# Interleaving the two column halves of a row tile's product, for three of four tiles, in a graph attention layer

### What does this kernel compute?

```python
# x (32, 512, 1024) f32, adj (32, 512, 512) 0 or 1, W (1, 1024, 1024), a: 16 heads of 2 x 64
Wh = x @ W                                   # (32, 512, 1024), seen as 16 heads of 64
e = leaky_relu(Wh . a[:64] + Wh . a[64:])    # one score for each row and head
att = softmax(where(adj == 0, NEG_INF, e))   # over the columns of adj
h = (att * adj) @ Wh                         # all of a row's kept columns share one coefficient
out = layernorm(x + elu(h))                  # over the 1024 columns
```

### What was edited?

For tiles 0, 1 and 2 of each batch (in the very first batch only tiles 1 and 2) both halves of the tile are made together: at each of the 8 blocks of the contraction the matmuls of half 0 and half 1 alternate, three for each half. Both banks of the tile must be free before it starts, and both are complete at its end. The number of matmuls and their operands are the same. Tile 3 stays as it was, half 0 and then half 1. Nothing changes on the other engines.

```diff
+            def wh_pair(q, s, t, before):
+                n = 8 * q + 4 * s + t
+                banks = [units[:, (C * t + c) % R, :] for c in range(C)]
+                for c in range(C):
+                    u = C * t + c
+                    if u >= R:
+
+                        pe.wait_ge(prod_done, 16 * q + 8 * s + u - R + 1)
+                    elif before > 0:
+
+                        pe.wait_ge(v_done, 16 * q + 8 * s - R + u + 1)
+                for k in range(K):
+                    if k % KC == 0:
+
+                        pe.wait_ge(xT_lo_done, 2 * n + k // KC + 1)
+                    for c in range(C):
+                        pe.matmul(banks[c], xT_hi[:, t % 2, k, :], w_hi[:, k, cols(c)], start=(k == 0), stop=False)
+                    for c in range(C):
+                        pe.matmul(banks[c], xT_hi[:, t % 2, k, :], w_lo[:, k, cols(c)], start=False, stop=False)
+                    for c in range(C):
+                        mm = pe.matmul(banks[c], xT_lo[:, t % 2, k, :], w_hi[:, k, cols(c)],
+                                       start=False, stop=(k == K - 1))
+                        if k == K - 1:
+                            mm.then_inc(wh_summed, 1)
+
...
             def batch(q, s, before, more, run):
                 for t in range(T):
-                    wh_unit(q, s, t, 0, before, run)
+                    together = t < T - 1 and (before > 0 or t > 0)
+                    if together:
+                        wh_pair(q, s, t, before)
+                    else:
+                        wh_unit(q, s, t, 0, before, run)
                     if t < T - 1 and pe_turns_x(run, before, t + 1):
                         turn_x(q, s, t + 1, before)
                     if run == 1:
                         turn_adj(q, s, t, before)
-                    wh_unit(q, s, t, 1, before, run)
+                    if not together:
+                        wh_unit(q, s, t, 1, before, run)
```

### Where does the old version spend its time?

One profiled execution on the slowest core, in us unless ns is written; L12 is line 12 of the kernel. 1 busy time (PEld: TensorE's weight loads), 2 busy tenths in 40 slices (PEclk: granted clock), 3 DMA queues, 4 the chain that ended last, 5 costly groups with the idle time before them and its releaser, 6 DMA issues.

```text
span 1972.2 us, 27306 instructions
## 1 busy us (share of the span) xinstructions
PE 1895.2 (96%) x8208; PEld 1538.2 (78%) x8208; DVE 1616.3 (82%) x2799; ACT 1173.0 (59%) x1583; POOL 646.1 (33%) x650
## 2 busy tenths in 40 slices
PE   8999999999999999999999999999999999999993
PEld 7877787777877778877778877778777788777782
DVE  6878887888888888878888888888888888888875
ACT  6555665566655566655666655666655666555653
POOL 0232332333333233333334333333332343333343
PEclk9999999999999999999999999999999999999996
DMA  7454544445444545444454445454444554445531
GB/s 222 112 123 141 140 120 120 120 141 138 130 124 122 140 134 138 130 120 120 141 138 132 131 122 134 141 138 120 130 119 134 141 137 127 120 130 141 139 97 55
DMA packets 389488, 256.28 MB, mean 130 GB/s; under 512 B 338128, under 2 KB 338128, under 8 KB 389328
## 3 DMA queue, kind: packets, MB, share of 16 engines
q1 hardware_dynamic: 389456, 255.91, 47.0%
HBM read 105.91 MB, written 67.11 MB: 88 GB/s over the span
## 4 chain that ended last, share of the span: by engine, by line
PE 35%; DVE 21%; DMA 11%; issue 11%; POOL 10%; ACT 8%; SPq 3%; DVEq 1%; ACTq 0%; POOLq 0%
PE units L445 20%; PE units L469 15%; DMA turning<-turning 9%; ACT turning L527 5%; POOL rstd L355 4%; DVE xT_lo L665 4%; DVE wh_lo L688 3%; DVE prod L693 3%; POOL var_eps L352 3%; ACT wh_hi L575 2%; DMA x_sb<-in_x 2%; DVE seen L711 2%; SPq L245 2%; DVE stats L815 2%; POOL shift L361 1%
## 5 line engine op out<-in xcount | busy, mean ns | idle before, releaser
L445 PE MATMUL units<-w_hi,xT_hi 128*128 128x512 f32 x2048 | 798.3, 390 | 2.1 <-DVE w_lo L909 2.1
L445 PE MATMUL units<-w_hi,xT_lo 128*128 128x512 f32 x2048 | 798.2, 390 | 0.0
L445 PE MATMUL units<-w_lo,xT_hi 128*128 128x512 f32 x2048 | 798.2, 390 | 0.0
L445 PEld LDWEIGHTS units<-w_hi,xT_hi 128*128 128x128 f32 x2048 | 385.1, 188 | 82.8 <-DVE xT_lo L665 2.5
L445 PEld LDWEIGHTS units<-w_hi,xT_lo 128*128 128x128 f32 x2048 | 385.0, 188 | 80.7
L445 PEld LDWEIGHTS units<-w_lo,xT_hi 128*128 128x128 f32 x2048 | 385.1, 188 | 80.4
L469 PE MATMUL units<-wh_hi,adjT 128*128 128x512 f32 x1024 | 411.7, 402 | 36.7 <-DVE v_sb L796 20.9
L345 POOL TENSOR_TENSOR x_sb<-p_sb,x_sb 128x1024 f32<-128x1024 f32 x127 | 329.7, 2596 | 311.0 <-DVE p_sb L805 310.6
L469 PE MATMUL units<-wh_lo,adjT 128*128 128x512 f32 x1024 | 405.3, 396 | 0.0
L352 POOL TENSOR_TENSOR var_eps<-mean_var,eps 128x1 f32<-128x1 f32 x128 | 83.3, 650 | 962.8 <-DVE mean_var L826 962.8
L665 DVE TENSOR_TENSOR xT_lo<-x_joined,xT_hi 128x512 fp32r<-128x512 f32 x252 | 303.0, 1245 | 0.4
(11 more groups left out here) (55 smaller groups left out, 1366.4 us busy)
## 6 DMA issues: line engine op xcount, KB each, us to landing
x_sb<-in_x SPq DMA_DIRECT2D x128, 512.0 KB, 3.4
out<-x_sb SPq DMA_DIRECT2D x128, 512.0 KB, 2.6
adj_int<-in_adj SPq DMA_DIRECT2D x128, 256.0 KB, 2.8
v_sb<-in_W SPq DMA_DIRECT2D x8, 256.0 KB, 6.5
x_sb<-in_W SPq DMA_DIRECT2D x8, 256.0 KB, 7.1
adjT_b<-adj_b SPq DMA_TRANSPOSE x128, 2.5
turning<-turning SPq DMA_TRANSPOSE x126, 4.5
p_sb<-in_a SPq DMA_DIRECT2D x1, 1024.0 KB, 10.3
```

The lines of the kernel that those rows point to most:

```text
L445: mm = pe.matmul(bank, xs[:, t % 2, k, :], ws[:, k, cols(c)], start=(k == 0 and i == 0), stop=(k == K - 1 and i == 2))
```

### How fast was the old version?

| | before |
|---|---|
| median of 3 runs | 1976.11 us |
| profiled execution, span | 1972.2 us |
| PE busy | 1895.2 us (96%), 8208 matmuls |
| DVE busy | 1616.3 us (82%) |
| ACT busy | 1173.0 us (59%) |
| POOL busy | 646.1 us (33%) |
| granted TensorE clock, mean | 0.992 |
| aggregation matmuls, PE idle before them | 36.7 us, of which 20.9 us ended by `v_sb` L796 |

### Did it help?

The kernel now needs 7.9% more time.

The kernel after takes 2132.53 us (median of 4 runs, 2126.0 to 2132.88) against 1975.58 us before on the same chip (median of 4, 1972.71 to 1978.82): 157 us more, ratio 1.079 (1.0777 to 1.0802). Divided among the 31 batches that are interleaved from tile 0 on, that is 5.1 us each.

A forecast was written before the change was run, and what follows sets the result against it. TensorE was taken to set the pace, VectorE close behind. 5.0 us of idle less about 0.5 us of filled gaps, 4.5 us a batch times 32, gave 1976 + 144 = 2120 us; predicted 2112 us, range 2045 to 2155.

The forecast's parts named there:

- What bounds the kernel: From a batch's first matmul to its last `wh_lo`: TensorE sets the pace, VectorE follows closely; `v_sb` already awaited 0.66 us.
- The size of the gap: Ahead of tile 0's first `wh_lo`: `wh_hi` comes at 11.7 us, VectorE is ready at 6.7, so idles 5.0 us.
- Can VectorE catch up: After tile 0's gap: hardly, as VectorE has few gaps and about 11.7 us of work a tile against a pair's 11.
- milder case: VectorE's waits for `wh_hi` behind the norm, about 2 to 3 us, also fill: 2 to 3 us a batch, 2040 to 2070 us.
- The sum: Per batch: 5.0 us of VectorE idle less about 0.5 us of filled gaps, 4.5 us; times 32, 144 us: 2120 us.
- Stalls of TensorE for x: Before tiles 2 and 3: x's chain behind a pair's end takes 11.8 us against 11, so TensorE stalls about 0.8 us.
- The prediction's way to a faster kernel: Interleaved matmuls come 0.213 us apart in place of 0.2275, saving 2 us a batch: 1912 us; chance of faster 0.06.

### Why was the prediction right?

**The main cause.** The change lets both halves of a tile end together, so the batch's first half-result comes about one unit of 24 matmuls later: ScalarE's first copy (`wh_hi`) starts 10.90 us into the batch in place of 5.69, and VectorE's `wh_lo`, the first thing it makes of a half-result, waits for that copy. VectorE, which runs its work in a fixed order, stands idle 4.8 us ahead of the batch's first `wh_lo` where it had gone straight on; these gaps add up to 148.8 us in 31 batches, and the kernel became 157 us slower. VectorE does not make them up: from that `wh_lo` to the last one of the batch it needs 40.0 us as before (40.1), and from there to the next batch's first matmul it is 13.4 us, 13.6 before. Two runs show it as cause and not only as company. Interleaving tile 0 alone cost 150 us (2122.07 against 1972.28 us). And moving 1.9 us of VectorE's own work into the gap gave 62.5 us back, 2.0 us in each of 31 batches; that was measured between two kernels that both also make x's planes earlier (2085.63 against 2148.18 us).

**What bounds the kernel (VectorE close behind TensorE): right.** TensorE was busy 96% of the span before, so the page suggests that VectorE at 82% has room. The prediction went by the timeline in place of the share: in it TensorE already waits 0.66 us for a VectorE result. After, TensorE waits 116.2 us ahead of the aggregation (36.7 before), of which 105.6 end with `wh_lo`.

**The size of the gap (5.0 us): right.** It was the pair's 11 us plus 0.7 us for the copy, less the 6.7 us at which VectorE arrived. Measured: 4.8 us.

**Can VectorE catch up (hardly): the outcome right, the reason wrong.** The prediction gave two reasons: that VectorE has few gaps between a batch's first matmul and its last `wh_lo`, and that its work is 11.7 us a tile, more than a pair's 11 us. The last `wh_lo` was to come 51.3 us into the batch in place of 46.8, and it came at 650.62 - 599.10 = 51.5 us. But in the batch looked at before, VectorE stood idle 1.30, 1.84, 1.12 and 1.84 us between its first `wh_lo` and its last, 6.1 us in all, and its work from one tile's first `wh_lo` to the next one's was 9.6, 11.8 and 9.5 us: 11.8 us only in the one stretch in which `xT_lo` took 3.5 us for its two halves in place of 1.3.

These gaps did fill. Apart from the 148.8 us, VectorE's waits for `wh_hi` fell from 152.8 to 61.5 us over the span, 91.3 us less, or 2.9 us a batch. Two other things took their place: the busy time of `xT_lo` rose by 59.7 us (303.0 to 362.7), and VectorE's waits for the DMA of x's planes by 34.4 us (44.4 to 78.8), 94.1 us together. So nothing was left over. The prediction had a milder case in which 2 to 3 us a batch of waits for `wh_hi` behind the norm fill and the kernel takes 2040 to 2070 us. Its condition came true, its time did not, because of these two costs, for which the prediction had no term. That its main sum lay near is in this part luck.

**The sum (4.5 us a batch, 144 us in all): a little small.** Measured are 5.1 us and 157 us. The sum took off 0.5 us a batch for gaps that fill; net of the two new costs, nothing was to be taken off. The predicted 2112 us lay below the sum's own 2120 us, on the side of the milder case.

**Stalls of TensorE for x, 0.8 us before tiles 2 and 3: mis-sized.** With the pair ending later, x for the tile after next starts on its way later: copy, planes, DMA, join, split on ScalarE, first half of `xT_lo`. That chain was priced at 11.8 us against a pair's 11. In the batch looked at it took 10.7 us, from the copy's start at 610.00 to 0.7 us behind `xT_lo`'s start at 620.03, as some of the steps overlap; there was no stall ahead of tile 2 and 0.39 us ahead of tile 3. Over the span these stalls come to 14.0 us, 0.5 us a batch in place of 1.6, and they did not set the end: the aggregation later waited 3.25 us for VectorE anyway. Ahead of the interleaved matmuls TensorE waited 2.1 us in all, so the need for two free banks at once cost next to nothing. The chain mattered through VectorE, which waited for the DMA about 1 us twice in a batch in place of once.

**What the prediction did not name: the clock.** After the 3.25 us stall the granted clock fell from 1.00 to 0.79 and 0.78 over the next two stretches of 4 us, and between 650 and 651 us it was 0.50, the lower of the two levels, 1.2 in place of 2.4 GHz; there matmuls came 0.43 us apart in place of 0.234. That is most of why TensorE's busy time grew by 64 us (1895.2 to 1959.0) with not one matmul more: 57 of the 64 are in the aggregation. It is tempting to book these 64 us as loss. With 12 matmuls in each stall whose result nothing reads the clock stayed full and only some 6.5 us came back (ratio 1.0757 against 1.079), because VectorE's chain would have held the aggregation up all the same. The Trainium skill, in TensorE: Matmul & The Clock Gate, Part 1, has the same two levels and says that the throttled state is the default, which activity lifts. The trace agrees in the two levels, 1.00 and 0.50 of full speed, and in that the lower one came behind an idle stretch.

**The prediction's way to a faster kernel (matmuls that alternate banks over one stationary tile come closer together, 1912 us): refuted.** Three pairs took 32.9 us for 144 matmuls, 0.228 us each, as before. Each matmul still had its own weight load (8208 of both).

**Losses overlap, they don't add.** Before, the first `wh_lo` of tiles 0, 1 and 2 starts 6.7, 19.4 and 32.3 us into the batch. With 11 us for a pair and 0.7 us for the copy, the pairs would give them at 11.7, 22.6 and 33.5 us, an estimate: slips of 5.0, 3.2 and 1.2 us. Once the first has pushed VectorE back by 5 us, it arrives late enough for the others. Interleaved alone the three cost 4.8, 2.9 and 2.4 us a batch, 316 us in sum, together 157 us. Tile 2 alone costs more than its slip. There VectorE's waits for `wh_hi` were no longer than before (138.7 us in all, 152.8 before), but the waits for the DMA were 24.2 us longer (68.6) and `xT_lo` was busy 58.9 us longer (361.9). With tile 1 alone neither of these rose (41.4 and 302.9 us), only the waits for `wh_hi`, by 91.1 us (243.9), and the kernel was 90.7 us slower: the plainest case of the mechanism.

**What stays open.** The gap was filled only in a kernel that also made x's planes earlier, which by itself took 2148.18 us (ratio 1.0901); filling it in the change as it stands was not tried. There the DMA of x's planes would probably hold VectorE up at the next step, so the gain may be less; that is argued, not shown. What the change would cost if `xT_lo` did not get slower was not tried either.

### What carries over to other kernels?

Ask for each engine behind the one that is busiest when it *first* gets something to do in a stage, not only how much it has to do: two results that end together in place of one after the other cost the in-order consumer one whole unit at the start of the stage, and a consumer with little slack carries that to the end. Where such delays occur several times in a stage, take the largest slip against each consumer's own time of arrival, and not their sum. Don't count on gaps in the consumer's timeline to make up for it either: here they did fill, but instructions that now met those of another engine and later transfers used up what was won. And when a stall slows the stalled engine's clock, don't book the slower instructions as a loss until something shows that they lie on the path.

### What did the runs show of the hardware?

- GpSimd and VectorE get in each other's way here, in both kernels. VectorE's `xT_lo` (two inputs in SBUF) has a median of 694 ns and a maximum of 2924 ns. It is slow where its second half meets GpSimd's residual sum, about twice a batch before and three times after, and so its busy time rose from 303.0 to 362.7 us. The residual sum in the kernel before:

```profile
620.62 2.71 POOL L345 TENSOR_TENSOR x_sb<-p_sb,x_sb 128x1024 f32<-128x1024 f32 x1 [6.96 <-DVE p_sb L805]
```

  It ends at 623.33 us, and the two halves of `xT_lo` that VectorE began at 620.36 us end at 623.88 us, after 3.52 us in place of 1.3. The Trainium skill, SBUF — State Buffer, Who interferes with whom, says that a VectorE instruction with two SBUF inputs contends with a GpSimd instruction that reads SBUF, and that the port pair they share is an exclusive lock, so that the later one waits. The trace agrees with about 2.2 us of blocking (2924 - 694 ns) for the half that began behind GpSimd's sum.
- Where the meeting is missed, the time isn't won in these kernels: GpSimd's `var_eps` and `rstd` then take 1.22 and 1.39 us in place of 0.19 and 0.55 us, ScalarE's norm waits for them, and VectorE waits 1.84 us for the copy behind the norm. In the kernel before `var_eps` ends at 632.42 us, beside VectorE's join (to 632.39), and `rstd` at 633.89 us, beside its `p_sb` (to 633.48). So in the kernels before and after tiles 1 to 3 have either 2.2 us of blocking or 1.84 us of idle time; where x's planes were also made ahead of the copy, the idle time at tiles 1 and 2 was 3.65 us. Why the two small sums are slow in just these places was not tested.
